# The out-attention's reciprocal on VectorE, ahead of the head attention's score steps

### What does this kernel compute?

```python
def _gat_heads(x, adj, W, a):
    O = W.shape[-1]
    Wh = jnp.einsum('bnf,hfo->bhno', x, W)
    f1 = jnp.einsum('bhno,ho->bhn', Wh, a[:, :O])
    f2 = jnp.einsum('bhno,ho->bhn', Wh, a[:, O:])
    e = f1[:, :, :, None] + f2[:, :, None, :]
    e = jnp.where(e > 0, e, LEAKY_ALPHA * e)
    e = jnp.where(adj[None, None] > 0, e, NEG_INF)
    attn = jax.nn.softmax(e, axis=-1)
    return jnp.einsum('bhnm,bhmo->bhno', attn, Wh)
...
h = jax.nn.elu(_gat_heads(enc_inputs, adj, W_heads, a_heads))
h = jnp.transpose(h, (0, 2, 1, 3)).reshape(B, N, -1)
out = _gat_heads(h, adj, W_out[None], a_out[None])[:, 0]
out = jax.nn.elu(out)
ffn = jnp.maximum(out @ w1 + b1, 0.0) @ w2 + b2
y = ffn + out
```

### What was edited?

In VectorE's list of a step, the call that waits for the out-attention's exponential of tile 2m and takes the reciprocal of its sum stands ahead of the head attention's score steps of tile 2p+3, where it stood behind them. Nothing else is changed.

```diff
@@ -1801,10 +1801,10 @@
                         h_lo(k + 1, 0)
                         y_lo(p, 1, 1, 1)
                         h_lo(k + 1, 1)
+                    if pair(m):
+                        ao_.dve_after_exp(nc, dve, 2 * m)
                     if pair(p + 1):
                         at.dve_before_exp(nc, dve, 2 * p + 3, p + 1, 1, fill1)
-                    if pair(m):
-                        ao_.dve_after_exp(nc, dve, 2 * m)
                     if pair(p):
                         elu(k + 2, 0)
                     if pair(p + 1):
```

### Where does the old version spend its time?

One profiled execution on the slowest core, in us unless ns is written; L12 is line 12 of the kernel. 1 busy time (PEld: TensorE's weight loads), 2 busy tenths in 40 slices (PEclk: granted clock), 3 DMA queues, 4 the chain that ended last, 5 costly groups with the idle time before them and its releaser, 6 DMA issues.

```text
span 3122.6 us, 65130 instructions
## 1 busy us (share of the span) xinstructions
PE 3046.7 (98%) x19337; PEld 2667.7 (85%) x19337; DVE 2335.3 (75%) x4889; ACT 1728.5 (55%) x4261; POOL 2020.5 (65%) x2773
## 2 busy tenths in 40 slices
PE   8999989999999999999999999999799999999997
PEld 6888878888888888888898888888688888888885
DVE  6777656777777777777777777775688888888886
ACT  3333335555555555555555555553467676776675
POOL 5666635565665656666565666651488888888886
PEclk9999999999999999999999999999899999999999
DMA  5555411112111111211111111112533323332320
GB/s 189 187 180 180 153 55 33 49 45 56 34 54 47 50 51 44 50 40 54 47 47 54 44 46 45 54 44 61 170 91 101 93 91 94 101 101 91 101 75 31
DMA packets 307718, 244.48 MB, mean 78 GB/s; under 512 B 149952, under 2 KB 215488, under 8 KB 307648
## 3 DMA queue, kind: packets, MB, share of 16 engines
q1 hardware_dynamic: 295872, 218.47, 23.9%
q10 hardware_dynamic: 9216, 16.78, 1.4%
q0 software_dynamic: 2560, 8.39, 0.8%
HBM read 159.68 MB, written 83.89 MB: 78 GB/s over the span
## 4 chain that ended last, share of the span: by engine, by line
PE 74%; issue 6%; POOL 4%; DVE 1%; ACT 1%; SPq 0%; DMA 0%; POOLq 0%; ACTq 0%; DVEq 0%
PE wop L2046 23%; PE hp L2032 19%; PE wop L47 10%; PE hp L2190 5%; PE hp L47 5%; PE agg L2015 4%; PE shared L2054 2%; PE shared L2157 2%; PE agg L2157 2%; POOL w_first L1236 1%; PE shared L248 1%; POOL g_terms L1304 1%; PE smallp L200 1%; POOL cols L389 0%; PE smallp L148 0%
## 5 line engine op out<-in xcount | busy, mean ns | idle before, releaser
L1236 POOL TENSOR_TENSOR w_first<-xd,v_row 128x512 f32<-128x512 f32 x480 | 678.4, 1425 | 401.9 <-DMA xd<-x_scratch 298.5
L2032 PE MATMUL hp<-yT_hi,big_hi 128*128 128x256 f32 x2048 | 594.4, 290 | 0.0
L2032 PE MATMUL hp<-yT_hi,big_lo 128*128 128x256 f32 x2048 | 579.3, 283 | 0.0
L2032 PE MATMUL hp<-yT_lo,big_hi 128*128 128x256 f32 x2048 | 579.0, 283 | 0.0
L2046 PE MATMUL wop<-big_hi,hT_hi 128*128 128x512 f32 x1024 | 424.4, 414 | 0.4 <-ACT v_row L1420 0.4
L1721 DVE TENSOR_TENSOR hT_lo<-ex,hT_hi 128x512 fp32r<-128x512 f32 x256 | 250.8, 980 | 209.6 <-ACT hT_hi L1395 209.6
L2046 PE MATMUL wop<-big_hi,hT_lo 128*128 128x512 f32 x1024 | 401.8, 392 | 0.0
L2046 PE MATMUL wop<-big_lo,hT_hi 128*128 128x512 f32 x1024 | 400.1, 391 | 0.0
L2032 PEld LDWEIGHTS hp<-yT_hi,big_hi 128*128 128x128 f32 x2048 | 392.1, 191 | 7.6 <-DVE yT_lo L1704 0.7
L2032 PEld LDWEIGHTS hp<-yT_lo,big_hi 128*128 128x128 f32 x2048 | 392.1, 191 | 3.1 <-issue 0.2
L2032 PEld LDWEIGHTS hp<-yT_hi,big_lo 128*128 128x128 f32 x2048 | 392.2, 191 | 0.0
(11 more groups left out here) (217 smaller groups left out, 7995.3 us busy)
## 6 DMA issues: line engine op xcount, KB each, us to landing
x0f<-in_x_turned SPq DMA_DIRECT2D x64, 256.0 KB, 2.7
xt<-in_x SPq DMA_DIRECT2D x64, 256.0 KB, 2.9
x_scratch<-w_first ACTq DMA_DIRECT2D x64, 256.0 KB, 2.3
xa<-x_scratch SPq DMA_DIRECT2D x64, 256.0 KB, 2.7
att_hi_scratch<-att_hi SPq DMA_DIRECT2D x64, 256.0 KB, 2.0
att_lo_scratch<-who SPq DMA_DIRECT2D x64, 256.0 KB, 2.0
att_hi<-att_hi_scratch SPq DMA_DIRECT2D x64, 256.0 KB, 3.6
att_lo<-att_lo_scratch SPq DMA_DIRECT2D x64, 256.0 KB, 4.3
```

What stands on the lines that cost most here:

```text
L1236: nc.gpsimd.tensor_tensor(terms[:, k % TR, :], xd[:], v_row[:, k, :], ALU.mult).then_inc(terms_ready, 1)
L2032: ins = nc.tensor.matmul(hp[half][:, s * 2 * P:(s + 1) * 2 * P], a, b, start=c == 0 and i == 0, stop=c == KC - 1 and i == 2)
```

### What were the times without the change?

| what | value |
|---|---|
| time, median of 3 runs | 3121.06 us |
| the profiled execution's own time | 3124.28 us |
| its span | 3122.6 us |
| PE busy | 3046.7 us (98%) |
| DVE busy | 2335.3 us (75%) |
| POOL busy | 2020.5 us (65%) |
| ACT busy | 1728.5 us (55%) |
| granted TensorE clock | 0.994 of full speed |

### What happened to the run time?

The edit hardly moved the run time (-0.15%).

The changed kernel took 3119.12 us against 3123.76 us for the kernel before, medians of 22 runs each; the ratio is 0.9985, 95% interval 0.9980 to 0.9991. (The 3121.06 us given above for the kernel before is the median of its first three runs.)

The account below looks back on a forecast made before the run. TensorE was taken as all but saturated, pausing for one transpose: -0.54 us there, +0.45 to +0.54 at the score product, so 0 to -3 us over 28 steps. Likeliest 3119.5 us, range 3108 to 3130.

Parts of the forecast that it names:

- The pause at the transpose goes away: TensorE's wait for the out-attention's probabilities disappears: about 0.54 us a step, at most 15 us over 28 steps.
- TensorE then waits at the score product: TensorE arrives about 0.5 us early at the next out-attention score product and waits for GpSimd's diagonal instead.
- The size of what is given back: At the score product +0.45 to +0.54 us a step returns, leaving a gain of 0 to 3 us over 28 steps.
- The time itself: Whole kernel: likeliest within the noise of before, 3119.5 us, range 3108 to 3130; chance of within 0.2% 0.52.
- GpSimd's probabilities hold up VectorE: Beside VectorE's head-score steps, a 0.35 us wait a step delays the diagonal: 10 us, 3131 us; slower by over 0.2%: 0.23.

Follow-up runs that it names:

- the fastest run: Changed kernel plus GpSimd's diagonal ahead of one product and ScalarE's dot behind the copy of the head transpose: 3113.42 us, ratio to before 0.9967.
- the reduction: Unused VectorE reduction put right ahead of the ELU: 3127.36 us on the changed kernel (ratio 1.0015), 3128.58 us on the kernel before (1.0016).

### Why was the prediction right, and which of its steps was off?

**The main cause.** The reciprocal's move takes TensorE's pause at the out-attention's transpose away, and the next out-attention score product takes most of it back, because its diagonal on GpSimd hangs on another reciprocal, the head attention's, that the change leaves where it was. Counted in one step from the aggregate ahead of it (the head attention's weighted sum on TensorE), the transpose starts 0.49 us earlier and that diagonal is done only 0.05 us earlier; the stage (29 steps) became 5.4 us shorter where the pause had been 15.0 us. With the diagonal also put ahead of one product on GpSimd, and a copy on ScalarE ahead of the instruction that sums this product, the same reciprocal's move made the stage 12.7 us shorter and the kernel 9.9 us faster (3113.42 us); these two moves without the reciprocal's gave 3123.33 us against 3123.27, nothing.

**The pause at the transpose goes away: right.** It was forecast at 0.54 us a step. The wait is gone from the list, and TensorE reached the transpose 0.49 us earlier.

**TensorE then waits at the score product: right.** In the changed kernel the weight load of the score product waits 12.4 us in 27 steps; no wait was listed for it before. A delay of 0.31 us put on VectorE ahead of the head reciprocal cost the changed kernel 0.27 us a step and the kernel before 0.18.

**The size of what is given back: this step failed.** It was put at 0.45 to 0.54 us a step, leaving 0 to 3 us of gain. It is 0.30 us at the next aggregate in the medians over the stage (0.50 us won at the transpose, 0.20 left; 0.49 and 0.14 in the one step shown), 5.4 us in the stage and 4.6 us in the medians of the whole kernel. The mis-sized term was the room that the score product still had. The transpose had started 0.25 us behind the probabilities it waited for, and the score product 0.27 us behind its diagonal, and the prediction took the two for the same lag, with nothing to spare. They were not the same. At the transpose the weight load and the matmul had started together, both 0.25 us behind. At the score product the load had started 0.07 us behind the diagonal and had run 0.20 us ahead of its matmul. In the changed kernel the load still starts 0.07 us behind, but only 0.03 us ahead, and the matmul follows the diagonal by 0.10 us (1224.84 against 1224.74). So the matmul had 0.17 us to spare, of which its own longer run (0.41 for 0.33 us) takes 0.08 back.

**The time itself: in part luck.** The forecast of 3119.5 us lies 0.4 us from the measured 3119.12. But it started from 3121.06 us, the median of three runs, and took 1.6 us off; the kernel before has a median of 3123.76 us over 22 runs, and the gain was 4.6 us. The low start and the small gain cancelled.

**GpSimd's probabilities hold up VectorE: did not happen.** The slow side of the forecast was a wait of 0.35 us a step between GpSimd's probabilities, now made beside VectorE's score steps, and those steps, ending at 3131 us. VectorE's leaky step took 1.00 us after and 1.07 before, and ended 8.17 and 8.15 us behind the aggregate. It ended 0.28 to 0.29 us behind a GpSimd product in both kernels, and the 0.08 us that the reciprocal now takes on VectorE ahead of it does not show at its end. The head attention's reciprocal came no later (11.06 us behind the aggregate, for 11.09). The probabilities took 0.72 us in place of 0.64; what stretched them was not tried. The Trainium skill, "SBUF — State Buffer", section "Who interferes with whom", says that a VectorE instruction with two SBUF inputs contends with a GpSimd instruction that reads SBUF, that the port pair they share is an exclusive lock, and that the order of issue decides who is blocked. The trace agrees, if the product lets go a little before its recorded end. Where the leaky step took 0.47 us in the kernel before, it had started 0.19 us ahead of the recorded end of a GpSimd product (1250.08); the two long ones, 1.07 and 1.00 us, reached 0.47 us from their end 0.18 and 0.19 us ahead of theirs (1222.78 before, 1217.56 after).

```profile
1249.89 0.47 DVE L211 SCALAR_TENSOR_TENSOR w_first<-w_first 128x256 f32<-128x256 f32 x1
```

**What stays open.** The head attention's transpose also waits in the changed kernel, 7.7 us in 29 steps, and 8.1 us in the fastest run. What that costs was not tried by an edit, but the steps can be compared: in the fastest run three steps of the stage have no such wait, and in them the next aggregate comes 17.42 to 17.44 us behind the one before, where the median is 17.53. That gives an estimate of 0.1 us a step, or 3 us, still to be won there. That it is the diagonal, and not the head probabilities alone, that holds the changed kernel rests on the timeline and on the wait that the reduction brought to the kernel before; the diagonal moved forward by itself gave nothing (3122.95 us), because another pause took its place.

### What carries over to other kernels?

A pause of a full engine is worth only the distance to the next thing that it will wait for: compare the releaser's end with the follower's start at every later wait of the step, also at those that the list of waits does not show. On TensorE look at the weight load as well as at the matmul: here a load that ran 0.20 us ahead of its matmul was 0.17 us of room that the matmul's own start did not show. The Trainium skill, "Perfetto Trace Analysis", section "Optimization Strategy", says to find the limiting engine's gaps and the semaphore that each waits for; the traces agree, and show that it has to be done again after each removal: the pause went from the transpose (15.0 us) to the score product (12.4 us) and, with the diagonal moved forward, to the out-attention's sums behind it (15.8 us). And work that is moved forward in an in-order list moves back what it overtakes: here a product that started 0.96 us later put a pause of 0.61 us a step on TensorE by way of ScalarE.

### What did the runs show of the hardware?

The lag from GpSimd's recorded end to TensorE's start under a wait is not one number. For the transpose of the probabilities, load and matmul started together, 0.24 to 0.25 us behind in 28 of the 29 steps of the kernel before (0.14 in the first). For the score product the load started 0.06 to 0.08 us behind the diagonal, in the kernel before and wherever it waited in the changed kernel. The matmul followed the diagonal by 0.26 to 0.31 us in the kernel before, where the load ran 0.19 to 0.23 us ahead of it, and by 0.09 to 0.11 us where the load was late and stood 0.03 us ahead. A pair of matmuls whose load came so late took 0.41 us in place of 0.33.

A 0.41 us reduction on VectorE delayed what followed by 0.33 us, and the moved 0.15 us reciprocal by 0.07 to 0.08 us (1216.33 to 1216.41 at the next instruction): here the cost of a short VectorE instruction was its distance from start to start, and not its recorded duration.
